# Mixtures of experts: a transposed down projection in three passes of high and low parts, with gates broadcast through DRAM

**Trace summary.** The page is one execution under the profiler, slowest core; times in us unless marked ns, Lnnn a source line. Parts: engine busy times, 40 slices in busy tenths (PEclk is TensorE's granted clock), DMA queues, the critical chain, the costliest instruction groups (busy, mean ns, idle before and its releaser), DMA issues.

```text
span 794.8 us, 12554 instructions
## 1 busy us (share of the span) xinstructions
PE 702.0 (88%) x4712; PEld 447.2 (56%) x4712; DVE 455.9 (57%) x1120; ACT 334.8 (42%) x500; POOL 286.8 (36%) x196
## 2 busy tenths in 40 slices
PE   1877699999999996889998999999999978778993
PEld 1564346555555543579974566555565535365883
DVE  7789885666666506566644755666656123647224
ACT  1642374555555552232216754444544432422330
POOL 4223270222220000112304787878788850002110
PEclk9999768999999998899999999999999988757998
DMA  9501000000000002103140001011100001000220
GB/s 241 116 1 38 27 1 1 13 2 13 14 13 14 13 12 80 54 0 107 65 105 0 21 22 32 1 32 33 34 2 12 13 13 54 0 2 26 64 69 12
DMA packets 24040, 27.30 MB, mean 34 GB/s; under 512 B 9011, under 2 KB 15643, under 8 KB 23987
## 3 DMA queue, kind: packets, MB, share of 16 engines
q1 hardware_dynamic: 23986, 26.59, 12.0%
HBM read 26.13 MB, written 0.28 MB: 33 GB/s over the span
## 4 chain that ended last, share of the span: by engine, by line
PE 72%; DVE 20%; ACT 3%; issue 3%; POOL 1%; DMA 1%; SPq 0%; DVEq 0%; ACTq 0%
PE PS L1720 19%; PE PS L1700 16%; PE PS L1670 8%; PE PS L1858 7%; PE PS L1843 7%; DVE mx L1162 3%; PE PS L1443 2%; PE PS L1451 2%; PE PS L1514 2%; DVE outs L1187 2%; PE PS L1465 1%; PE PS L1732 1%; PE PS L1433 1%; PE PS L1815 1%; DVE hat L1000 1%
## 5 line engine op out<-in xcount | busy, mean ns | idle before, releaser
L1162 DVE TENSOR_REDUCE mx<-PS 128x1 f32<-128x500 f32 (+2 forms) x352 | 210.7, 647 | 105.1 <-PE PS L1670 104.8
L855 ACT ACTIVATE P<-PS 125x896 f32<-125x896 f32 x192 | 170.6, 917 | 171.0 <-PE PS L1700 156.8
L1670 PE MATMUL PS<-Kh,Qh 64*128 64x500 f32 (+1 forms) x448 | 123.9, 375 | 5.1 <-DVE mx L1162 2.4
L653 POOL TENSOR_TENSOR sums<-sums,P 125x896 f32<-125x896 f32 x48 | 101.2, 2109 | 35.7 <-ACT P L855 33.8
L683 POOL TENSOR_TENSOR wl<-we,wh 128x1024 fp32r<-128x1024 f32 (+1 forms) x16 | 30.0, 1881 | 215.8 <-DVE wh L1257 215.8
L1670 PEld LDWEIGHTS PS<-Kh,Qh 64*128 64x128 f32 x448 | 70.4, 193 | 66.4 <-issue 33.3
L1700 PE MATMUL PS<-Ql,Kh 64*125 64x448 f32 x384 | 98.7, 402 | 0.0
L1720 PE MATMUL PS<-P,craw 125*64 125x448 f32 x384 | 82.8, 552 | 0.0
L1720 PE MATMUL PS<-P,XX 125*64 125x448 f32 x384 | 82.6, 552 | 0.0
L1700 PE MATMUL PS<-Qh,Kh 64*125 64x448 f32 x384 | 82.6, 369 | 0.0
L1700 PE MATMUL PS<-Qh,Kl 64*125 64x448 f32 x384 | 78.7, 372 | 0.5 <-DMA Qh<-negT 0.5
(11 more groups left out here) (227 smaller groups left out, 966.1 us busy)
## 6 DMA issues: line engine op xcount, KB each, us to landing
we<-in_W SPq DMA_DIRECT2D x16, 256.0 KB, 2.7
rden<-inverses SPq DMA_DIRECT2D x28, 112.0 KB, 2.7
Y<-in_ctxT SPq DMA_DIRECT2D x8, 375.0 KB, 3.0
we<-in_gp SPq DMA_DIRECT2D x8, 256.0 KB, 2.7
we<-in_up SPq DMA_DIRECT2D x8, 256.0 KB, 3.1
we<-in_dp SPq DMA_DIRECT2D x8, 256.0 KB, 2.6
craw<-in_ctx SPq DMA_DIRECT2D x1, 2016.0 KB
wA<-in_a_li SPq DMA_DIRECT2D x3, 256.0 KB, 18.4
```

The source lines that it names most:

```text
L653: pool.tensor_tensor(sums[:, m % 2], sums[:, m % 2], P[:, 1, :, t, :], ALU.add).then_inc(pair_added, 1)
L855: sc.activation(P[:, n % 2, h2, :, :], PS[0:KP, 2 * h2:2 * h2 + 2, 0:HALF], ACT.Exp, scale=scale) \
L1162: v.tensor_reduce(dst, src, AX.X, ALU.max).then_inc(max_read[t], 1)
L1670: ins = pe.matmul(PS[:, max_bank(call, b, m, t), k * n:(k + 1) * n], q[:, r * 128:(r + 1) * 128], Kh[64 * t:64 * t + 64, b % 3, o:o + n], ...
```

**Old kernel.**

- time, median of 3 runs: 798.56 us (796.91 to 800.53)
- profiled execution, its own time: 796.51 us
- span of the profile: 794.8 us
- TensorE (PE) busy: 702.0 us, 88%
- VectorE (DVE) busy: 455.9 us, 57%
- ScalarE (ACT) busy: 334.8 us, 42%
- GpSimd (POOL) busy: 286.8 us, 36%
- chain that ended last: PE, DVE, ACT, issue: 72%, 20%, 3%, 3%
- PE L1858, down projection, on the chain: 7% of the span
- PE L1843, up projections, on the chain: 7% of the span
- mean granted TensorE clock: 0.928

**Computes.**

```python
# first mixture (SiLU, gated)
comb = zeros((T, 8)).at[arange(T)[:, None], top_idx].add(softmax(top_vals))
for e in range(8):
    g = einsum('th,ih->ti', t, gate_proj[e])
    u = einsum('th,ih->ti', t, up_proj[e])
    oe = einsum('ti,hi->th', silu(g) * u, down_proj[e])
    out = out + comb[:, e:e + 1] * oe
return h + out.reshape(B, S, H)

# second block: causal attention of 16 heads of width 8, then the mixture (ReLU)
wei = einsum('bhtf,bhsf->bhts', q, k) * d ** (-0.5)
wei = softmax(where(tril, wei, -inf), axis=-1)
...
h = relu(einsum('nd,edf->enf', flat, W1) + b1[:, None, :])
eo = einsum('enf,efd->end', h, W2) + b2[:, None, :]
moe = einsum('ne,end->nd', combine, eo)
out = y + layernorm(moe.reshape(b, t, d), ln2_g, ln2_b)
```

**Patch.** The down projection now makes a feature-major result of 128 channels by 448 tokens. Its weights are the stationary operand and the activations stream, in three passes of high and low parts. ScalarE rounds each chunk of activations and the down weights to the high parts (`ah`, `w2h`); VectorE subtracts for the low parts of the activations (`al`), GpSimd for those of the weights (`w2l`). The gate of a token is then one value along the free axis, so the gates (8 x 448) are stored to DRAM and loaded back into all 128 partitions, in three parts (experts 0-1, 2-3, 4-7), on the queue of the weights' loads. VectorE multiplies an expert's result by its gates, GpSimd adds the products of the experts up, and TensorE brings the sum back to token-major with identity matmuls, onto the residual or the gated biases in PSUM. The loops over experts are written out. SiLU products and ReLUs are written back into PSUM, where the up projections now have four banks; the ReLU of chunk 2 runs on VectorE.

In the last self-attention the causal mask is put into PSUM by an identity matmul of rounded operands, ahead of the scores, and the masked keys are handed on in two halves.

```diff
             def moe(call, gate_w):
...
-                def down(e, par):
-                    pe.wait_ge(down_loaded[par], (e - par) * 8 + (call * EXPERTS * 8 + 16))
...
-                    for t in range(TILES):
-                        for c in range(FCH):
-                            mm = pe.matmul(PS[0:TP, 4 + par, t * C:(t + 1) * C], tok(act[:, par, c, :], t),
-                                           we[:, par, (2 - call) * 512 + c * C:(2 - call) * 512 + (c + 1) * C],
-                                           start=c == 0, stop=c == FCH - 1)
-                    mm.then_inc(dn_ps, 1)
...
+                def down(e):
+                    pe.wait_ge(w2_split, e + EXPERTS * call + 1)
+                    pe.wait_ge(lo_done, base + (e + 1) * FCH)
+                    if e == 1:
+                        pe.wait_ge(combT_ready, call + 1)
+                    if e >= 2:
+                        pe.wait_ge(gated, e - 1 + EXPERTS * call)
+                    for i, (w, x) in enumerate(((w2h, ah), (w2l, ah), (w2h, al))):
+                        for c in range(FCH):
+                            mm = pe.matmul(PS[:, 4 + e % 2, 0:TOK], w[:, e % 2, c * 128:(c + 1) * 128], x[:, e % 2, c, :],
+                                           start=i == 0 and c == 0, stop=i == 2 and c == FCH - 1)
+                    mm.then_inc(dn_ps, 1)
...
+                def add_to_sum(x, last):
+                    for t in range(TILES):
+                        mm = pe.matmul(PS[0:TP, 1, t * C:(t + 1) * C], x[:, t * TP:(t + 1) * TP], ident[:, :],
+                                       start=False, stop=last and t == TILES - 1)
+                    return mm
+
+                for e in range(EXPERTS):
+                    up(e)
+                    if e == 0:
+                        transpose_gates()
+                    if e:
+                        down(e - 1)
+                begin_sum()
+                down(EXPERTS - 1)
+                pe.wait_ge(acc_added, (EXPERTS - 2) * (call + 1))
+                add_to_sum(acc, False)
+                pe.wait_ge(gated, EXPERTS * (call + 1))
+                add_to_sum(tmp[:, 1, :], True).then_inc(moe_ps, 1)
```

ScalarE and VectorE, for one expert:

```diff
+            def experts(call, e):
+                up = (silu, relu)[call]
+                up(e, 0)
+                up(e, 1)
+                high_part(e, 0, call)
+                if call == 0:
+                    up(e, 2)
+                high_part(e, 1, call)
+                up(e, 3)
+                high_part(e, 2, call)
+                high_part(e, 3, call)
+                if e + 1 < EXPERTS:
+                    high_down(e + 1, call)
...
+            for e in range(EXPERTS):
+                if 1 <= e < EXPERTS - 1:
+                    high_weights(e + 1, 0)
+                times_silu(e, 0)
+                times_silu(e, 1)
+                low_part(e, 0, 0)
+                if e == 0:
+                    move_gates(0)
+                times_silu(e, 2)
+                low_part(e, 1, 0)
+                times_silu(e, 3)
+                low_part(e, 2, 0)
+                low_part(e, 3, 0)
+                if e >= 2:
+                    times_gate(e - 2, 0)
...
+            def times_gate(e, call):
                 g = e + EXPERTS * call
...
+                v.tensor_tensor(tmp[:, e % 2, :], PS[:, 4 + e % 2, 0:TOK], combB[:, e, :], ALU.mult).then_inc(gated, 1)
```

The queue of the loads, and the causal mask:

```diff
+                def broadcast_gates(g):
+                    e0, e1 = GATE_GROUPS[g]
+                    sp.dma_start(combB[:, e0:e1, :].rearrange("p e t -> p (e t)"),
+                                 gates[e0:e1].rearrange("e t -> (e t)").partition_broadcast(128)) \
+                        .then_inc(gates_loaded[g], 16)
+
+                next_up(2)
+                next_up(3)
+                next_down(2)
+                sp.wait_ge(combT_ready, call + 1)
+                sp.dma_start(gates, combT[:, :]).then_inc(gates_stored, 16)
+                sp.wait_ge(gates_stored, 16 * (call + 1))
+                broadcast_gates(0)
+                for e in range(4, EXPERTS + 1):
+                    if e < EXPERTS:
+                        next_up(e)
+                    next_down(e - 1)
+                    if e < 6:
+                        broadcast_gates(e - 3)
...
+                        if call == 1:
+                            if p == 0 and c == 0:
+                                pe.wait_ge(causal_rounded, 2)
+                            pe.matmul(PS[0:ROWS120, bank, 0:n].rearrange("p (h k) -> p h k", k=SEQ),
+                                      ident_r[0:ROWS120, 0:ROWS120],
+                                      causal_r[0:ROWS120, :].unsqueeze(1).broadcast_to([ROWS120, HEADS // 2, SEQ]),
+                                      start=True, stop=False)
...
-                        later = mask_causal[0:ROWS120, :].unsqueeze(1).broadcast_to([ROWS120, HEADS, SEQ])
-                        v.tensor_tensor(dst, x, by_bank(later), ALU.add).then_inc(s_read, 1)
-                        v.wait_ge(s_read, p + 1)
-                        seq(v.tensor_reduce(neg, keys_of(p, call), AX.X, ALU.max, negate=True))
```

More of the change, by code:

```diff
@@ L102, in sem @@
             return ctx.enter_context(nc.semaphore(name))
+        gates = nc.dram_tensor("gates", (EXPERTS, TOK), f32, kind="Internal").ap()
         inverses = nc.dram_tensor("inverses", (HQ,), f32, kind="Internal").ap()
@@ L110, in build_program @@
         pack = sb("pack", [128, TP])
+        ident_r = sb("ident_r", [128, 128], f32r)
+        causal_r = sb("causal_r", [128, SEQ], f32r)
         mask_later = sb("mask_later", [128, SEQ])
@@ L301, in build_program @@
         dn_ps = sem("dn_ps")
-        dn_added = sem("dn_added")
+        w2_high = sem("w2_high")
+        w2_split = sem("w2_split")
+        hi_done = sem("hi_done")
+        lo_done = sem("lo_done")
+        gated = sem("gated")
+        acc_added = sem("acc_added")
+        gates_stored = sem("gates_stored")
+        gates_loaded = [sem("gates_loaded%d" % g) for g in range(3)]
+        relu_moved = sem("relu_moved")
+        tc_ready = sem("tc_ready")
+        moe_ps = sem("moe_ps")
+        moe_read = sem("moe_read")
         centred = sem("centred")
@@ L384, in col, with up_bank @@
             return cols[:, COLS.index(name):COLS.index(name) + 1]
[L386 to L392, removed]
+        GATE_GROUPS = ((0, 2), (2, 4), (4, EXPERTS))
+        def up_bank(call, c):
+            return (6, 7, 0, 1)[c] if call == 0 else (2, 3, 6, 7)[c]
+        moe_out = PS[0:TP, 1, :].rearrange("p (t c) -> p t c", t=TILES)
         @block.sync
@@ L494, in load_experts, with next_up, next_down @@
                 sp.wait_ge(u_ready, call + 1)
[L495 to L516, removed]
+                for e in range(2):
+                    load_weights(call, e, 0, first, up_loaded)
+                    load_weights(call, e, first, first + 1, down_loaded)
+                def next_up(e):
+                    sp.wait_ge(up_split, e - 1 + EXPERTS * call)
+                    load_weights(call, e, 0, first, up_loaded)
+                def next_down(e):
+                    sp.wait_ge(w2_split, e - 1 + EXPERTS * call)
+                    load_weights(call, e, first, first + 1, down_loaded)
+                def broadcast_gates(g):
[16 more added lines that the diff above has]
+                        broadcast_gates(e - 3)
             load_experts(0)
@@ L927, in _, with high_down @@
             gate(0)
-            def silu(e, _par, _has_next):
-                for c in range(FCH):
[L931 to L938, removed]
+            def high_down(e, call):
+                first = (2 - call) * 512
+                sc.wait_ge(down_loaded[e % 2], 16 * (e // 2 + 1) + EXPERTS * 8 * call)
+                if e >= 2:
+                    sc.wait_ge(dn_ps, e - 1 + EXPERTS * call)
+                sc.activation(w2h[:, e % 2, :], we[:, e % 2, first:first + 512], ACT.Identity).then_inc(w2_high, 1)
@@ new lines, in high_part @@
+            def high_part(e, c, call):
+                m = e * FCH + c + EXPERTS * FCH * call
+                if call == 0:
+                    sc.wait_ge(mul_done, m + 1)
+                elif c == 2:
+                    sc.wait_ge(relu_moved, e + 1)
+                else:
+                    sc.wait_ge(g_moved, EXPERTS * FCH + 3 * e + (1, 2, 0, 3)[c])
+                if e >= 2 and c == 0:
+                    sc.wait_ge(dn_ps, e - 1 + EXPERTS * call)
+                sc.activation(ah[:, e % 2, c, :], PS[:, up_bank(call, c), 0:TOK], ACT.Identity).then_inc(hi_done, 1)
@@ new lines, in silu, with relu @@
+            def silu(e, c):
+                m = e * FCH + c
+                sc.wait_ge(g_ps, m + 1)
+                if e:
+                    sc.wait_ge(mul_done, m - FCH + 1)
+                sc.activation(sg[:, c, :], PS[:, 2 + c % 2, 0:TOK], ACT.Silu).then_inc(g_moved, 1)
+            def relu(e, c):
+                m = e * FCH + c
+                sc.wait_ge(g_ps, m + 1 + EXPERTS * FCH)
```

(143 more changed lines are left out.)

156 lines of the change are left out of this document (76 added, 80 removed).

**After the run.** The edit saved 3.2% of the run time.

The changed kernel takes 772.33 us (median of 4 runs, 770.36 to 776.85) against 798.78 us (4 runs, 796.91 to 800.53): 26.5 us less, a ratio of 0.9678 with a 95% interval of 0.9639 to 0.9718. The profiled execution was the longest of the four, 776.85 us with a span of 774.9 us, so the two traces lie only 19.9 us apart.

A forecast was written before the change was run, and what follows sets the result against it. The prediction took TensorE to bound the first mixture and ScalarE the second; gains of 9.8 us, 9 us and 4 us (last self-attention) sum to 23 us, so 776 us from 798.56 us, range 767 to 788 us.

The forecast's parts named there:

- The down projection at 2.43 us: Both mixtures, per expert: 12 matmuls of 0.202 us on TensorE take 2.43 us, 1.06 us less than the old 3.49 us.
- The first mixture was put at 9.8 us: First mixture: TensorE sets the pace; eight experts give 8.5 us, vanished issue 2.77 us, closing sums cost about 1.5 us.
- 2.77 us of issue near the loop's end: First mixture, near the loop's end: 2.77 us of issue on the chain should go once the loops are written out.
- closing sums in PSUM: End of the first mixture: the sums, which nothing hides there, cost about 1.5 us.
- The second mixture was put at 9 us: Second mixture: seven periods at 1.3 us less give 9.1 us, last down projection 1.1 us, closing sums take 1.5 us back.
- eight passes of up to 0.65 us: Second mixture, per expert: ScalarE's ReLUs, high parts and rounding take 5.2 us and become the limit, over TensorE's 4.86 us.
- The attention was put at 4 us: Last self-attention: causal additions go and first scores start earlier, less the cost of mask matmuls; net 4 us.
- VectorE's four causal additions: Last self-attention: the causal addition, four passes of 1.09 us on VectorE, goes.
- an earlier start of the first scores: Last self-attention: with half of the masked keys enough to begin, the first scores start some 2.6 us earlier.
- the mask matmuls: Last self-attention: eight added matmuls, at most 0.4 us each at the slow clock, cost up to 3.2 us.
- The gates' way through DRAM: Mixtures: the gates' store and load lies behind the first two experts and should stay hidden.
- The strongest way to slower: Second mixture: waits on splits halve TensorE's clock, 26 us more over eight experts, about 811 us; slower given 0.06.

**Why the prediction was right, and where it was wrong.**

The forecast was 776 us (767 to 788) from a gain of 23 us; 772.33 us and 26.5 us were measured. The main cause is that TensorE, which sets the pace in both mixtures of experts, has less to do for each expert: the down projection takes 2.43 to 2.48 us in place of 3.49 us, sixteen times, while ScalarE, VectorE and GpSimd had room for the splitting. With both mixtures changed and the attention left as it was, the kernel gained 17.9 us; with only the attention changed it gained 8.5 us; together that is the whole difference.

**The down projection at 2.43 us was right.** It was priced at 12 matmuls of 0.202 us from the up projections beside it, and the trace has 2.43 us for the 12 in the first mixture and 2.48 us in the second. With the transposed layout in a single float32 pass it took 3.01 us, against 3.49 us token-major. So 0.48 us of the 1.06 us come from the layout and 0.58 us from the rounded passes. The layout's part is what the columns would give: for each chunk of hidden units the old form streamed 4 x 128 = 512 columns against stationary tiles of only 112 tokens, the new form streams 448, and 3.49 x 448 / 512 = 3.05 us. The rounded passes stream three times as many columns as one pass, but at 0.202 us for 448 of them instead of two instructions of 0.376 us.

**The first mixture was put at 9.8 us, and gave 6.9 us.** The step that failed is the 2.77 us of issue near the loop's end, which was to go with the loops. It was not idle time: the timeline of the kernel before has all 32 matmuls of that down projection there, running for 3.65 us, and with the loops written out and the down projection left alone the same gap stayed and the mixture took the same 73.1 us. A chain row that says `x8` where its neighbours say `x32` had the answer in it: 0.82 + 2.77 = 3.59 us is the length of one down projection. The steady part gave 1.06 us per expert as forecast.

Two more terms of that sum missed, and nearly cancel. The closing sums in PSUM were to cost 1.5 us and cost nothing net: the last two down projections with all that follows them, up to the finished sum, take 7.6 us in place of 9.8 us, which is the 2 x 1.06 us of the projections and a little more. The sums add 0.88 and 1.84 us, but two additions of VectorE on the chain, 1.14 us each, are gone. The start of the mixture was put at nothing and lost 1.6 us (from the gates' projection to the first down projection 14.7 us against 13.1 us). Of this, 1.0 us is a single small step of the gates on VectorE, which took 1.18 us in place of 0.18 us while GpSimd formed the low part of the first down weights (last section). For the rest, TensorE waits 1.1 us for a SiLU that ScalarE makes only after the first high parts and a rounding of down weights.

**The second mixture was put at 9 us, and gave 10 to 12 us.** The mis-sized term is ScalarE's: eight passes of up to 0.65 us were to make 5.2 us per expert and set the pace. The period is 4.96 us and TensorE's. In the steady window of the changed kernel (727.00 to 756.75 us) 48 passes of ScalarE took 24.19 us, 0.50 us each, though their mean durations are 0.55 to 0.63 us: consecutive passes overlap, so means must not be added up. ScalarE's groups there, high parts, ReLUs and the rounding of down weights:

```profile
L989 ACT ACTIVATE ah<-PS 128x448 fp32r<-128x448 f32 x24 | 11.8, 554 | 0.0
L1002 ACT ACTIVATE PS<-PS,cols 128x448 f32<-128x448 f32 x19 | 11.6, 612 | 0.7 <-PE PS L1947 0.7
L977 ACT ACTIVATE w2h<-we 128x512 fp32r<-128x512 f32 x6 | 3.8, 632 | 5.5 <-PE PS L1960 5.5
```

The Trainium skill (ScalarE: Activation LUTs, section "What ACT_TABLE_LOAD costs") states that back-to-back ACTIVATEs overlap by about 93 ns; the trace agrees, with about 80 ns on average over the 48. With one of the three passes left out the period fell to 4.05 us and ScalarE was busy for 20.22 of 20.52 us. So ScalarE's own limit is about 4 us per expert, not 5.2. Not all of the shorter period is the down projection: with the down projection left as before, loops written out and four PSUM banks instead of two, TensorE no longer waited for a ReLU and the period was 5.92 us. So 0.5 us of the 1.5 us per expert are the wait and 1.0 us the new down projection.

**The attention was put at 4 us, and gave 8.5 us.** The sum had 4.4 us for VectorE's four causal additions, 2.6 us for an earlier start of the first scores, and 3.2 us taken back by the mask matmuls. VectorE's busy time fell by 4.35 us, though only three of the four additions, 3.3 us, stood on the chain. The mask matmuls took 2.4 to 2.7 us there. The earlier start came to 2.0 us: where the projections of queries and keys ahead of the scores took 2.5 us, the first scores began 7.5 us after the stage with the old form and 5.6 us with the new one; where the projections took 4.85 us, 9.9 and 7.9 us. Together these terms make some 2.8 us, and the stage took 6.5 us less.

The step that failed is the clock. The sum priced the added mask matmuls at the slow clock and held the clock itself fixed. In the old stage VectorE had three passes per pair of batches between two groups of scores, and the granted clock was 0.67 to 0.73 of full in three executions; with two passes it was 0.77 to 0.96 in five, and the stage took 39.7 us on average instead of 46.2 us. In these 6.5 us TensorE's busy time fell from 35.2 us to 31.2 us although it has eight matmuls more, and its idle time from 11.0 us to 8.5 us. So some 4 of the 6.5 us are work of TensorE done at a higher clock, and 2.5 us are shorter waits. Which part of the new attention lets the clock recover was not isolated, nor the remaining 2 us to the 8.5 us of the medians.

**The gates' way through DRAM stayed hidden, as forecast.** No wait on a load stands on the chain between the experts, and TensorE is busy for all of the steady windows.

**The strongest way to slower did not happen.** It had TensorE at half the clock in the second mixture because of waits on the splits. From the first down projection to the last expert there were none, and the granted clock was 1.00 there. Only the start showed such a thing: TensorE waited for the first low part, the granted clock was 0.50 from 718 to 724 us, and the 12 up matmuls of the second expert took 4.74 us in place of 2.48 us, once. In another execution they took 2.98 us with a short wait between them, and in the kernel before such a group took 4.28 us.

The errors that made the forecast too high, in ScalarE's limit and in the clock, outweighed those that made it too low, in the first mixture. That the total came within 4 us is therefore partly luck: against their forecasts the three parts gained 3 us less, 1 to 3 us more and 4.5 us more.

**What to carry to other kernels.**

Where TensorE is busy without a gap and the others are at half, split float32 products into rounded high and low parts and let the other engines do the splitting; and lay the product out so that the stationary operand is a full 128 x 128 and fewer columns stream (448 in place of 512 here). When you add up an engine's load for a new period, use the busy time of a window and not the mean durations, and read a row of issue on the chain only after the timeline has shown that nothing ran there. Taking a pass off the engine between two groups of matmuls can be worth more than the pass, if TensorE's clock recovers with it, as it did here; take such a gain from medians of several executions, since two traces of the changed kernel differed by 4.4 us in that stage alone.

**What the runs showed of the hardware.**

The same kernel meets different clocks at the same place. In the window of 300 to 330 us the changed kernel had a granted clock of 0.89 in one execution and 0.77 in another:

```profile
300.00:330.00 30.00, 23.52 (x127) 14.03 (x128) 16.00 (x53) 7.03 (x13) 5.03 (x2) 0.89 0.28 88
```

```profile
300.00:330.00 30.00, 22.96 (x119) 14.53 (x119) 13.04 (x36) 7.03 (x13) 5.03 (x2) 0.77 0.27 89
```

The first mixture began 3.8 us later in the second of them, and inside the mixture, at a clock of 1.00, both took 66.1 us. Here the first mixture, which keeps TensorE busy, can be compared between single traces; the attention, which leaves gaps, took 42.4 and 38.0 us in the same two and cannot be, to better than some 4 us.

A rounded matmul of 448 columns took 0.202 us back to back and a plain float32 one two instructions of 0.376 us, 3.7 times as long; three rounded passes cost 0.81 of one float32 pass. The Trainium skill (TensorE: Matmul & The Clock Gate, section "Back-to-back issue gap") gives N / 2.4 + 2.5 ns at the full clock as the isolated gap of one matmul with N columns, which makes an estimate of 189 ns here. The rounded matmuls came to 202 to 207 ns, so the measurement decides.

A small step of VectorE was held up by a pass of GpSimd. Seven additions of the gates, 112 x 4 values each, in the kernel before, in the changed kernel without the low weights' product, and in the changed kernel with a single float32 pass, where GpSimd only copies the down weights (timelines; start us, us, engine line operation):

```profile
343.80 1.38 DVE L1028 TENSOR_TENSOR gt<-gt 112x4 f32<-112x4 f32 x7
```

```profile
343.94 2.38 DVE L1101 TENSOR_TENSOR gt<-gt 112x4 f32<-112x4 f32 x7
344.01 1.27 POOL L715 TENSOR_TENSOR w2l<-we,w2h 128x512 fp32r<-128x512 f32 x1 [22.51 <-ACT w2h L977]
```

```profile
344.82 1.70 DVE L1100 TENSOR_TENSOR gt<-gt 112x4 f32<-112x4 f32 x7
344.88 0.61 POOL L715 COPY w2l<-we 128x512 f32<-128x512 f32 x1 [22.48 <-ACT w2h L976]
```

Beside a GpSimd pass of 1.27 us the seven lose 1.0 us, beside one of 0.61 us they lose 0.3 us. In the changed kernel the step that took 1.18 us ended at 346.53 us, and GpSimd's pass at 346.49 us.
